# Per-round order tables, four PSUM banks for the first token block, stacked bias rows and running log-decay sums in an audio-tower kernel

### What is the reference?

```python
# 1: token mixing
h = silu(conv1x1(x)); h = silu(conv3(h)); h = conv1x1(h)
y = layer_norm(h + x)
y = layer_norm(ff2(gelu(ff1(y))) + y)
h = max_pool(y, 3, stride 1)                     # 748 tokens
# 2: decayed linear attention, 8 heads of 16
q, k = elu(.)+1; v = ...; lam = 0.9 + 0.1*sigmoid(x @ decay_w.T + decay_b)
cum = clip(cumsum(log(lam), over tokens), -50, 50)
out = (q*exp(cum)) . cumsum(k*exp(-cum) v) / den
h = h + rms_norm(out @ out_w.T + out_b) * scale
# 3: feed-forward with a shared part and 8 experts in 2 groups, top 2
out_shared = swiglu(f @ shared_in_w.T) @ shared_out_w.T + shared_out_b
routed = cnt @ expert_out_bias                   # cnt: 1.0 for each chosen expert
for e in range(8):
    routed = routed + comb[:, e:e+1] * (swiglu(f @ expert_in_w.T) @ expert_out_weight[e].T)
h = h + out_shared + routed
```

### Which lines change?

Five edits. (1) The one list of steps for all rounds, made by an even merge of the stages, gives way to one string for each round that says which stage takes its next step. (2) For the first pair alone stage A uses four PSUM banks (0 to 3), by sequence and chunk, and its waits are set to that. (3) For the cumulative sum POOL adds up the log decays of the earlier tiles (one multiply by ones and four adds for each sequence), and TensorE makes one product with ones in place of five. (4) The bias rows are split into a high and a low part of type float32r, stacked to 18 rows; the count table is made twice over, and its product is of float32r. (5) Some buffers share room (`dk` with `lam`, two of the routing tables, the comparison table with a hidden buffer). The diff is cut; the bank numbers of ScalarE and VectorE for stage A change to `a_bank(p, s, c)` as on TensorE, z and h as y.

```diff
-def merged(**stages):
-
-    row = [((at + 0.5) / len(steps), stage, name) for stage, steps in stages.items() for at, name in enumerate(steps)]
-    return [(stage, name) for _, stage, name in sorted(row)]
-
-
-def order():
-    conv, norms, heads = a_steps()
-    attention, tail = b_steps()
-    first = attention.index("s4")
-    units = [f"c{n}" for n in range(BACK)]
-    second = HIDDEN_UNITS + SHARED_UNITS + 6
-    return (merged(A=conv, B=attention[:first], C=units[:HIDDEN_UNITS])
-            + merged(A=norms, B=attention[first:], C=units[HIDDEN_UNITS:second])
-            + merged(A=heads, B=tail, C=units[second:]))
-
-
-ORDER = order()
 LAG = dict(A=0, B=1, C=2)
 ROUNDS = PAIRS + LAG["C"]
 
 
+ORDERS = [
+    "A" * 38,
+    ("BABAABAABBABBAABABBABAABABABABBBAABBBBBABBBAABABBABBBBAAABBBABBAAAAAAAAAABBABBBA"),
+    ("ACCBCBCACABCCBCBCCACBCBACBBCCACACACBCACBBACABCCACBCABACCCAACABCCBBBACCAACABACBBCABBBABCABBCBCCACABAC"
+     "ABACABBBCCBCCBACACCBCCAACBCBACBACBBA"),
+    ("ACCBCBCACABCCBCBCCACBCBACBBCCACACACBCACBBACABCCACBCABACCCAACABCCBBBACCAACABACBBCABBBABCABBCBCCACABAC"
+     "ABACABBBCCBCCBACACCBCCAACBCBACBACBBA"),
+    ("CBCBCBBBBBCBBBCBBCBBBCCCCCBBBCCCCCBBCBCBCBCCCCBBCCBBCBCCCBCCBCCCCCCCCCBCCCCBBBCCCCBCCBCCBCCBCBCBBB"),
+    "C" * 56,
+]
+
+
+STEPS = dict(A=sum(a_steps(), []), B=sum(b_steps(), []), C=[f"c{n}" for n in range(BACK)])
+
+
 def walk(**stages):
 
     for t in range(ROUNDS):
         running = {n: stage(t - LAG[n]) for n, stage in stages.items() if 0 <= t - LAG[n] < PAIRS}
-        for n, name in ORDER:
-            if n in running:
-                done = next(running[n])
-                assert done == name, (done, name)
+        for n in ORDERS[t]:
+            name = next(running[n])
+            assert name in STEPS[n], (n, name)
...
+        earlier = [t[:, 0, 0:(NT - 1) * HEADS].rearrange("p (t n) -> p t n", t=NT - 1) for t in ntm]
+        dk = lam
...
+        rt = [rt[0], rt[1], rt[2], rt[1], rt[3], rt[4], rt[0]]
...
+        cmp_room = sb("h_shared10", [D, 2 * npair])
         cmp8 = cmp_room[:, :].rearrange("p (g a b) -> p g a b", a=EG, b=2 * EG)
-        cnt_t = cmp_room[0:EXP + 1, 0:SEQ].rearrange("p (c n) -> p c n", c=NCH)
+        cnt_t = sb("cnt_t", [2 * (EXP + 1), NCH, CH], F32R)
+        bias_r = sb("bias_r", [2 * (EXP + 1), D], F32R)
+        bias_h = q_room[0:2 * (EXP + 1), 0:D].bitcast(F32R)
+        bias_s = q_room[0:2 * (EXP + 1), D:2 * D]
+        second = sb("second", [2 * (EXP + 1), 1])
...
+        def a_bank(p, first, second):
+            return second + (2 * first if p == 0 else 0)
...
+                    if name == "lam":
+
+                        for s in range(2):
+                            pool.wait_ge(*after("log_ready", p, s + 1))
+                            TT(earlier[s][0:TOK, 0, :], logl[s][0:TOK, 0, :], w("ones", 0, HEADS, TOK),
+                               ALU.mult).then_inc(S["earlier_sum"], 1)
+                            for t in range(1, NT - 1):
+                                pool.wait_ge(*after("earlier_sum", p, s * (NT - 2) + t))
+                                last = TT(earlier[s][0:TOK, t, :], earlier[s][0:TOK, t - 1, :], logl[s][0:TOK, t, :],
+                                          ALU.add)
+                                last.then_inc(S["earlier_sum"] if t < NT - 2 else S["earlier_ready"], 1)
...
                 for c in range(NCH):
-                    if c == 0:
+                    if c == 0 or wide:
                         pe.wait_ge(*after("h2_ready", p, 2))
                     else:
                         pe.wait_ge(*after("r1_ready", p, 2))
                     for s in range(2):
                         rows = slice(HALF * s, HALF * (s + 1))
                         lo, hi = WCOLS["expand"]
-                        mm(PS[:, s, 0:CH], W[rows, lo:hi], h2[rows, cols(c)], start=True,
+                        mm(PS[:, a_bank(p, c, s), 0:CH], W[rows, lo:hi], h2[rows, cols(c)], start=True,
                            stop=True).then_inc(S["pe_expand"], 1)
                     yield f"expand{c}"
 
                 for s in range(2):
                     for c in range(NCH):
-                        pe.wait_ge(*(after("y_ready", p, c + 1) if s else after("r1_ready", p, 4)))
-                        to_tm(r, s, c, c).then_inc(S["pe_t"], 1)
+                        pe.wait_ge(*(after("y_ready", p, c + 1) if s and not wide else after("r1_ready", p, 4)))
...
                 for n, name in enumerate(("q", "k")):
                     for s in range(2):
                         for c in range(NCH):
-                            if n == 0 and s == 0:
+                            if wide:
+                                pe.wait_ge(*(after("in_relu", p, sc(s, c) + 1) if n
+                                             else after("n3_ready", p, sc(s, c) + 1)))
+                            elif n == 0 and s == 0:
                                 pe.wait_ge(*after("n3_ready", p, c + 3))
                             else:
                                 pe.wait_ge(*after("in_relu", p, 4 * n + 2 * s + c - 1))
-                            mm(PS[:, c, 0:CH], w(name), n3[s][:, cols(c)], start=True,
+                            mm(PS[:, a_bank(p, s, c), 0:CH], w(name), n3[s][:, cols(c)], start=True,
                                stop=True).then_inc(S["pe_k" if n else "pe_q"], 1)
...
-                        pe.wait_ge(*(after("ktm_ready", p, c + 1) if s else after("v_ready", p, c + 3)))
-                        to_tm(k, s, c, c).then_inc(S["pe_tk"], 1)
+                        if wide:
+                            pe.wait_ge(*after("v_ready", p, sc(s, c) + 1))
+                        else:
+                            pe.wait_ge(*(after("ktm_ready", p, c + 1) if s else after("v_ready", p, c + 3)))
+                        to_tm(k, s, c, a_bank(p, s, c)).then_inc(S["pe_tk"], 1)
                     yield f"k_tm{s}"
                     if s == 0:
                         yield "lam"
 
                 for s in range(2):
                     pe.wait_ge(*after("log_ready", p, s + 1))
-                    pe.wait_ge(*after("ktm_ready", p, s + 3))
+                    pe.wait_ge(*after("ktm_ready", p, s + (1 if wide else 3)))
                     dst = PS[0:TOK, s, 0:NT * HEADS].rearrange("p (t n) -> p t n", t=NT)
                     mm(dst, w("tri", p=TOK), logl[s][0:TOK, :, :], start=True, stop=False)
-                    for before in range(1, NT):
-                        last = mm(dst[:, before:NT, :], w("ones", p=TOK), logl[s][0:TOK, 0:NT - before, :],
-                                  start=False, stop=before == NT - 1)
-                    last.then_inc(S["pe_cum"], 1)
+                    pe.wait_ge(*after("earlier_ready", p, s + 1))
+                    mm(dst[:, 1:NT, :], w("ones", p=TOK), earlier[s][0:TOK, :, :], start=False,
+                       stop=True).then_inc(S["pe_cum"], 1)
...
-                        last = mm(PS[0:TOK, 7, j * D:(j + 1) * D], cnt_t[:, c, tile(j)],
-                                  w("bias_rows", p=EXP + 1), start=False, stop=j == TPC - 1,
-                                  skip_group_check=True)
+                        last = mm(PS[0:TOK, 7, j * D:(j + 1) * D], cnt_t[:, c, tile(j)], bias_r[:, :],
+                                  start=False, stop=j == TPC - 1, skip_group_check=True)
...
+                    dve.wait_ge(bias_in, 32)
+                    V.tensor_copy(bias_h[:, :], bias_s[:, :]).then_inc(bias_split, 1)
+                    dve.wait_ge(bias_split, 3)
+
+                    V.scalar_tensor_tensor(bias_r[:, :], bias_h[:, :].bitcast(F32), second[:, :], bias_s[:, :],
+                                           ALU.mult, ALU.add).then_inc(bias_split, 1)
...
-                        V.tensor_tensor(cnt9[0:TOK, :, 0:EXP].rearrange("p t (a b) -> p t a b", a=GROUPS),
-                                        rt[4][0:TOK], chosen, ALU.mult).then_inc(S["cnt_ready"], 1)
+                        for half in range(2):
+                            one = half * (EXP + 1)
+                            last = V.tensor_tensor(
+                                cnt9[0:TOK, :, one:one + EXP].rearrange("p t (a b) -> p t a b", a=GROUPS),
+                                rt[4][0:TOK], chosen, ALU.mult)
+                        last.then_inc(S["cnt_ready"], 1)
```

More of the change, by code:

```diff
@@ L198, in build @@
         cum = lam2
-        dk = [sb(f"dk{s}", [D, NT, HEADS]) for s in range(2)]
+        earlier = [t[:, 0, 0:(NT - 1) * HEADS].rearrange("p (t n) -> p t n", t=NT - 1) for t in ntm]
+        dk = lam
         dk4 = sb("dk4", [D, 2, NT, HEADS])
@@ L231, in build @@
         kept = [[sb(f"kept{i}{s}", [D, NT, D]) for s in range(2)] for i in range(3)]
-        rt = [sb(f"rt{i}", [D, 2 * NT, GROUPS, EG]) for i in range(7)]
+        rt = [sb(f"rt{i}", [D, 2 * NT, GROUPS, EG]) for i in (0, 1, 2, 4, 5)]
+        rt = [rt[0], rt[1], rt[2], rt[1], rt[3], rt[4], rt[0]]
         rr = [sb(f"rr{i}", [D, 2 * NT * GROUPS]) for i in range(5)]
```

(52 more changed lines are left out.)

43 lines of the change are left out of this document (26 added, 17 removed).

### Where does the old version spend its time?

One profiled execution on the slowest core, in us unless ns is written; L12 is line 12 of the kernel. 1 busy time (PEld: TensorE's weight loads), 2 busy tenths in 40 slices (PEclk: granted clock), 3 DMA queues, 4 the chain that ended last, 5 costly groups with the idle time before them and its releaser, 6 DMA issues.

```text
span 784.5 us, 10629 instructions
## 1 busy us (share of the span) xinstructions
PE 636.0 (81%) x3840; PEld 446.6 (57%) x3840; DVE 494.0 (63%) x1656; ACT 232.1 (30%) x559; POOL 190.9 (24%) x231
## 2 busy tenths in 40 slices
PE   5444797877598799988887899986878999768995
PEld 2222454545475666666655666664757667558773
DVE  0446446784845756868767467859664446976374
ACT  2212723126432332243323431253223201125200
POOL 0421113310331413103323322104232310523111
PEclk9555878999568999999899899999978999999998
DMA  5100001000001000000000000000000000000000
GB/s 189 39 0 1 0 1 40 1 1 0 0 1 40 1 1 1 2 0 21 1 20 1 1 1 1 1 2 20 0 21 1 1 1 1 21 0 21 0 17 23
DMA packets 8115, 9.75 MB, mean 12 GB/s; under 512 B 288, under 2 KB 6272, under 8 KB 8064
## 3 DMA queue, kind: packets, MB, share of 16 engines
q1 hardware_dynamic: 8064, 9.08, 3.7%
HBM read 6.02 MB, written 3.06 MB: 12 GB/s over the span
## 4 chain that ended last, share of the span: by engine, by line
PE 52%; DVE 31%; issue 7%; ACT 5%; POOL 3%; DMA 1%; POOLq 0%; SPq 0%; ACTq 0%; DVEq 0%
PE PS L601 5%; DVE ntm L968 5%; PE PS L753 4%; PE PS L755 3%; PE PS L730 3%; PE PS L754 3%; PE PS L628 3%; PE PS L623 3%; DVE sm L1070 3%; PE PS L707 3%; PE PS L453 3%; PE PS L471 2%; DVE st L953 2%; DVE kept L1260 2%; PE PS L448 2%
## 5 line engine op out<-in xcount | busy, mean ns | idle before, releaser
L753 PE MATMUL PS<-w_hi,h_hi 128*125 128x512 f32 x192 | 86.9, 453 | 32.4 <-DVE acc L1260 32.3
L707 PE MATMUL PS<-f_hi,w_hi 128*128 128x250 f32 x192 | 64.3, 335 | 30.5 <-DVE h_exp L1232 14.0
L1070 DVE TENSOR_TENSOR sm<-PS,weights 125x500 f32<-125x500 f32 x96 | 60.3, 669 | 45.5 <-PE PS L601 45.2
L755 PE MATMUL PS<-w_hi,h_lo 128*125 128x512 f32 x192 | 78.6, 409 | 0.0
L754 PE MATMUL PS<-w_lo,h_hi 128*125 128x512 f32 x192 | 78.1, 407 | 0.0
L1260 DVE SCALAR_TENSOR_TENSOR kept<-PS,comb,kept 125x128 f32<-125x128 f32 x192 | 65.6, 342 | 11.4 <-PE PS L755 11.4
L707 PEld LDWEIGHTS PS<-f_hi,w_hi 128*128 128x128 f32 x192 | 39.5, 206 | 52.5 <-issue 19.5
L753 PEld LDWEIGHTS PS<-w_hi,h_hi 128*125 128x125 f32 x192 | 36.4, 190 | 56.0 <-DVE acc L1260 48.0
L379 POOL TENSOR_TENSOR q_own<-q,weights 128x500 f32<-128x500 f32 x48 | 48.9, 1030 | 74.6 <-PE PS L601 66.2
L909 ACT ACTIVATE sil<-PS 128x250 f32<-128x250 f32 x96 | 36.4, 379 | 92.2 <-PE PS L709 89.6
L968 DVE TENSOR_SCALAR ntm<-PS,mv,rstd 125x128 f32<-125x128 f32 x144 | 48.0, 402 | 19.8 <-POOL rstd L356 19.8
(11 more groups left out here) (147 smaller groups left out, 1333.5 us busy)
## 6 DMA issues: line engine op xcount, KB each, us to landing
x<-x_cm SPq DMA_DIRECT2D x8, 375.0 KB, 3.7
out<-kept SPq DMA_DIRECT2D x8, 312.5 KB
kept<-wsplit SPq DMA_DIRECT2D x4, 384.0 KB, 8.0
weights<-wpack SPq DMA_DIRECT2D x1, 884.0 KB, 6.9
out<-kept SPq DMA_DIRECT2D x8, 61.5 KB
weights<-wpack SPq DMA_DIRECT2D x1, 456.0 KB, 3.6
```

The costliest lines, as they stand in the source:

```text
L707: mm(dst, part(name, 0, col, col + D), f_hi[s][:, cs], start=True, stop=False)
L753: mm(dst, hi, part("expert_out", 0, col, col + BANK), start=hh == 0, stop=False)
L755: last = mm(dst, lo, part("expert_out", 0, col, col + BANK), start=False, stop=hh == 1)
L1070: V.tensor_tensor(sm[s][0:TOK, QH * half:QH * (half + 1), :], src, causal, ALU.mult).then_inc(S["masked"], 1)
```

### How fast was the old version?

| what | value |
| --- | --- |
| time, median of 3 runs | 780.81 us (780.5 to 789.29) |
| the profiled execution's own time | 786.32 us |
| its span in the trace | 784.5 us |
| mean granted TensorE clock | 0.891 |
| PE (matmul) busy | 636.0 us, 81% |
| PEld (weight load) busy | 446.6 us, 57% |
| DVE busy | 494.0 us, 63% |
| ACT busy | 232.1 us, 30% |
| POOL busy | 190.9 us, 24% |
| chain that ended last, by engine | PE 52%, DVE 31%, issue 7%, ACT 5%, POOL 3%, DMA 1% |

### What happened to the run time?

Change in run time: -9.4%.

The changed kernel takes 711.02 us (median of 4 runs, 709.88 to 714.22), the kernel before, beside it, 785.05 us: a ratio of 0.906, with a 95% interval of 0.899 to 0.914. The predicted 756 us and its range (738 to 771) lie well above it. The profiled execution took 710.65 us, its span is 708.9 us.

What follows compares the result with a forecast made beforehand. From 105 us on TensorE's in-order queue was taken as the bound, VectorE close behind; before that, a chain of short dependent steps. Gains of 8 + 5 + 4 + 8 = 25 us gave 756 us, range 738 to 771.

Steps and rivals of the forecast that it cites:

- the three terms: Forecast gains outside the step order: fewer products with ones 8 us, bias product 5 us, first-round PSUM banks 4 us.
- the order tables: Step order, rounds two to five: no work removed, better interleave could win some 10 us; counted as 8 us.
- the way to a slower kernel: Four merged rounds: same-stage steps in succession make TensorE wait, each losing 10 us, 804 us; slower by over 2%: 0.04.
- The four banks: First round: ff2's second half and expand stop waiting (ff2 1.1 us), q loses some 2 us of waits; net 4 us.
- The running sums by POOL: Cumulative sum: four of five products with ones go, saving 11 us; POOL's operations give back 3 us; net 8 us.
- The bias product: Each of 16 chunks: float32r takes three passes, not six, 0.43 us less, 7 us; after costs net 5 us.

### Why was the prediction wrong: the order was priced at 8 us and is worth 56 to 66?

**The main cause of the gain is the order of the steps.** The new strings put into the kernel before, with nothing else changed, made it 726.42 us against 792.39 us beside it, 66 us less. With all other edits in and the old order, the kernel took 767.34 us against 711.37 us with the new one, so the order added last is 56 us. The prediction had the direction right and the sum of the other edits nearly (17 us said, 15 to 25 us measured), but that nearness is in part luck: two of the three terms were too high and one too low. The term that failed is "I count 8 us" for the order tables. It rests on a bound of some 10 us won over four rounds, for which no reason is given; for the way to a slower kernel the prediction itself allowed 10 us in each round.

**Where that term went wrong, first: only one round's idle time was counted.** The prediction named the 24 us for which TensorE stands idle in the first merged round. Over the four merged rounds of the kernel before it is 89.7 us (26.2, 21.9, 24.8 and 16.8: the round's length less TensorE's busy time). The new order alone leaves 48.2 us. So 41.4 us came from waits: those before hidden units fell from 27.7 to 4.3 us, those before expert units from 32.3 to 17.9, and those for the output of a layer norm from 12.3 to 5.5, while 4.8 us of waiting before the attention's scores came in new.

**Second: the clock had no price.** With the new order alone, practically the same matmul records kept TensorE busy for 490.5 in place of 513.3 us in these rounds, 22.8 us less, where the granted clock went from 0.81 to 0.91, 0.94 to 0.98 and 0.96 to 0.99; in the fifth round, at 0.95 both times, busy time changed by 0.4 us. That a wait alone can lower the clock was shown by one put into the changed kernel. With TensorE held for 8.2 us twice, 16.5 us in all, it took 734.37 us, against 713.84 us with the same wait cut to 2.5 us in all and 711.37 us without it. Behind the first long wait the clock was 1.2 GHz for 3.1 us, and a hidden unit's product took 0.41 instead of 0.28 us; around the first short wait, of 1.26 us, the clock stayed at 2.4 GHz. The Trainium skill says in Perfetto Trace Analysis, section Matmul Optimizations, that the matmul engine scales its power by its utilization, so that matmuls should run back to back; the trace with the long wait agrees, by these numbers. The waits that the order took away were at most 3.8 us long each. That they, taken together, had held the clock down is argued from idle time and clock moving together in three rounds, and not shown by a run of its own.

**What the new order does.** Hidden units and expert units use two PSUM banks in turn, and VectorE empties them when its own in-order list comes there. In the old order a layer norm's statistics or an attention mask stood in front (1.28 and 1.26 us in one stretch of the trace), and in the third round of the changed kernel with the old order TensorE waited 11.3 us before hidden units (2.8 of them at the seam to the next round) and 10.0 us before expert units; with the new strings 1.0 and 6.7 us. The new string for the first half of the round alone took the first wait away (1.0 us left) and left the second (12.1 us); the new string for the second half alone did the reverse (8.3 and 6.7 us). Each alone gave about half of the round's 22 us. An even merge of the stages in the changed kernel took 760.26 us, only 7 us better than the old order, and in rounds three and four the pace of each stage is nearly that of the old order, so there the gain lies in where single steps stand. In round five, which gained least, the pace changed as well.

**The four banks were 6.8 us, not 4.** With two banks put back in the first round alone, the kernel took 718.38 us against 711.55 us, and the first round was 102.1 us in place of 95 to 96. From ff2's first product to the transposes it took 1.6 us longer, where 1.1 us were forecast, and TensorE waited 1.2 us for ScalarE before q, where 2 us were forecast. Some half of the round's 6 us is busy time of TensorE (55.6 against 52.1 us, at a granted clock of 0.67 against 0.69), which the prediction had not counted. The Trainium skill's page Perfetto Trace Analysis, section Matmul Optimizations, asks for all eight PSUM banks to be used; this case agrees as far as it goes, for the round in which two were in use and six lay idle: two more were worth these 6.8 us, and no run used all eight in that round.

**The running sums by POOL were forecast at 8 us, and their gain is not clear of the scatter.** With five products in place of the sums put back alone the kernel took 714.82 us (707.4 to 718.3), against 711.55 us (709.5 to 712.1). The prediction put the saved products at 11 us and POOL's price at 3 us. The price was about right, 2.0 us of waiting in the first two rounds. The saving was too high, since it was taken from the kernel before, where the clock was lower: ten records took 2.03 us in its first round, and 1.22 us in the changed kernel with five products put back. There the products with ones take 10.2 us in all, with the running sums 3.8 us, so 6.4 us are saved and 4.4 us are left.

**The bias product was forecast at 5 us and is worth about 3.3 us** (714.83 us, 714.4 to 717.8, with float32 alone put back). Its records halved as forecast, 0.86 us to 0.48 us for a chunk.

**The last round did not gain**, although its bias products did: it is 78.8 us after and 78.5 before, and 76.4 us with the old order in the changed kernel. In two further profiles of the changed kernel it is 80.7 and 80.9 us. With the new order VectorE has more left to do in it (148 instructions, 47.3 us, against 141 and 44.4 us with the old order). That this is the cause, and why the new order of the fifth round leaves it over, was not tried.

**What stays open.** Which single moves in the strings carry the gain was not separated further than the two halves of a round, and no kernel with a higher clock but the same waits was tried, so the 41 and 23 us are an accounting of one pair of traces, not two separate experiments. The buffers that share room were never undone alone. The kernels with half an order and with inserted waits ran on other chips than the changed kernel they are compared with; its median was 711.0, 711.4 and 711.6 us each time that it was run.

### What carries over to other kernels?

Where several engines walk one list of steps in order, count the bottleneck engine's idle time over all rounds and name the wait behind each part of it before you price a reorder: here 90 us stood there, and moving steps alone took back 41. Then add what the clock may give back: here 41 us less of waiting went with 23 us less of busy time for the same products, and 14.0 us more of inserted waiting cost 20.5 us. Price a removed product at the clock it would have in the new kernel, and set against it what its replacement makes TensorE wait.

### What was not expected of the hardware?

The kernel before spread from 778.5 to 797.5 us over 40 runs on several chips, and the changed one from 709.1 to 714.2 us over 14. Why is not known: the kernel before has more waits, but with five products put back alone the kernel spread over 11 us too (707.4 to 718.3). And a chain of five small POOL operations of 0.20 to 0.26 us each lasted 1.32 us in the first round (89.60 to 90.92 us), slightly longer than ten matmul records of the products with ones at the high clock, 1.22 us.
